# Paced head loads and an expert stage with row tiles, in a Mamba tower with a mixture of experts on eight cores

**Profiler page.** One profiled execution on the slowest core, in us unless ns is written; L12 is line 12 of the kernel. 1 busy time (PEld: TensorE's weight loads), 2 busy tenths in 40 slices (PEclk: granted clock), 3 DMA queues, 4 the chain that ended last, 5 costly groups with the idle time before them and its releaser, 6 DMA issues.

```text
span 141.6 us, 2510 instructions; the slowest of 8 cores (138.6 to 141.6 us)
## 1 busy us (share of the span) xinstructions
PE 123.0 (87%) x869; PEld 88.5 (62%) x869; DVE 81.2 (57%) x212; ACT 66.8 (47%) x199; POOL 54.1 (38%) x82
## 2 busy tenths in 40 slices
PE   7688298899899599899779989968999999999970
PEld 2257194788587389768568967747884444656640
DVE  5515007996463899546499934469975473212131
ACT  0304723981347688056498506749811174225201
POOL 0001127994015999111699802369950000000000
PEclk9999757999999999999999999999999999999996
DMA  3855996000007689999999999000000000000000
GB/s 87 228 138 114 223 264 166 5 2 2 0 0 192 151 244 281 269 234 223 238 237 225 241 238 229 18 2 5 0 0 0 0 5 0 0 0 0 5 0 14
DMA packets 5748, 15.15 MB, mean 107 GB/s; under 512 B 1412, under 2 KB 2880, under 8 KB 5736
## 3 DMA queue, kind: packets, MB, share of 16 engines
q1 hardware_dynamic: 4936, 14.61, 42.5%
q10 hardware_dynamic: 800, 0.38, 1.4%
HBM read 14.94 MB, written 0.05 MB: 106 GB/s over the span
## 4 chain that ended last, share of the span: by engine, by line
PE 65%; DVE 12%; DMA 10%; ACT 8%; issue 2%; SPq 1%; DVEq 0%
PE psY L443 16%; PE psY L569 6%; DMA inw_sb<-in_in_w_dram 6%; ACT dA L642 4%; PE psX L410 4%; DMA outw_sb<-in_out_w_dram 4%; PE psB L548 4%; PE psC L548 4%; PE psY L492 4%; PE psO L453 3%; PE psB L368 3%; PE psX L383 3%; PE psB L410 3%; DVE acc L755 2%; PE psC L341 2%; PE psB L364 2%
## 5 line engine op out<-in xcount | busy, mean ns | idle before, releaser
L443 PE MATMUL psY<-hs,ident 128*128 128x192 f32 x128 | 23.9, 337 | 0.0
L996 POOL TENSOR_TENSOR hs<-hs,Cb 128x384 f32<-128x384 f32 x24 | 23.3, 993 | 0.0
L443 PEld LDWEIGHTS psY<-hs,ident 128*128 128x128 f32 x128 | 20.3, 189 | 2.1 <-DVE hs L809 0.7
L642 ACT ACTIVATE dA<-dt,na_sb 128x60 f32<-128x60 f32 x72 | 17.9, 333 | 7.9 <-DVE dt L780 7.9
L492 PE MATMUL psY<-zeros 128*128 128x512 bf16 x66 | 19.2, 428 | 1.0 <-DVE zeros L847 1.0
L987 POOL TENSOR_TENSOR dtA<-dt,na_sb 128x384 f32<-128x384 f32 x20 | 16.4, 843 | 0.3
L671 ACT ACTIVATE lnv<-mv,eps_col 64x1 f32<-64x1 f32 x6 | 1.8, 297 | 26.9 <-DVE mv L822 26.9
L492 PEld LDWEIGHTS psY<-zeros 128*128 128x128 bf16 x66 | 6.8, 109 | 8.4 <-issue 3.0
L800 DVE TENSOR_TENSOR_SCAN hs<-dA,psZ 128x384 f32<-128x384 f32 x12 | 11.3, 943 | 0.4
L800 DVE TENSOR_TENSOR_SCAN hs<-dA,psX 128x384 f32<-128x384 f32 x12 | 11.2, 937 | 0.0
L648 ACT ACTIVATE dA<-dtA 128x360 f32<-128x360 f32 x20 | 9.5, 497 | 2.5 <-POOL dtA L987 2.3
(11 more groups left out here) (151 smaller groups left out, 220.6 us busy)
## 6 DMA issues: line engine op xcount, KB each, us to landing
wi_sb<-in_wi_dram SPq DMA_DIRECT2D x8, 576.0 KB, 18.7
wo_sb<-in_wo_dram SPq DMA_DIRECT2D x8, 576.0 KB, 21.3
inw_sb<-in_in_w_dram SPq DMA_DIRECT2D x3, 576.0 KB, 7.4
outw_sb<-in_out_w_dram SPq DMA_DIRECT2D x4, 288.0 KB
xpw_sb<-in_xp_w_dram SPq DMA_DIRECT2D x4, 192.0 KB
tokw_sb<-in_tok_w_dram SPq DMA_DIRECT2D x2, 288.0 KB, 6.4
inw_sb<-in_in_w_dram SPq DMA_DIRECT2D x2, 288.0 KB, 8.0
pat_sb<-in_patches_dram ACTq DMA_DIRECT2D x1, 192.0 KB, 3.9
```

The costliest lines, as they stand in the source:

```text
L443: mm = pe.matmul(y_in, ident[:, :], by_state(unit(hs, i), i)[:, :, n, :], start=False, stop=last, skip_group_check=True)
L642: a = act.activation(seqs(by_state(unit(dA, i), i)[:, c, n, :])[:, :, 1:T], seqs(dt[:, c, :])[:, :, 1:T], ACT.Exp, scale=na_sb[:, l, c, U0 ...
L996: pool.tensor_tensor(by_state(unit(hs, i), i), by_state(unit(hs, i), i), Cb[:, m0:m0 + n, :].unsqueeze(1).to_broadcast([128, C, n, NTOK]), ...
```

**Starting point.**

- device time, median of 3 runs: 144.17 us (143.56 to 144.76)
- profiled execution, own time: 143.41 us
- its span, slowest core: 141.6 us (cores 138.6 to 141.6)
- TensorE matmuls (PE), busy: 123.0 us, 87%
- VectorE (DVE), busy: 81.2 us, 57%
- ScalarE (ACT), busy: 66.8 us, 47%
- GpSimd (POOL), busy: 54.1 us, 38%

**Computes.**

```python
h = patches @ tok_W.T + tok_b                       # 768 -> 192
x = h
for l in range(4):                                  # four Mamba layers
    xin, z = split(x @ in_w[l].T)                   # 192 -> 2 x 384
    xc = silu(causal_conv4(xin) + conv_b[l])
    dt, Bs, Cs = split(xc @ xp_w[l].T)              # 12, 16, 16
    dt = softplus(dt @ dt_w[l].T + dt_b[l])
    s = scan(exp(dt * -exp(A_log[l])), dt * xc * Bs)   # 16 states, 16 steps
    y = (sum(s * Cs) + xc * Dp[l]) * silu(z)
    x = layernorm(y @ out_w[l].T) * ln_g[l] + ln_b[l] + x
h = layernorm(h + x)
w, idx = softmax_top2(h @ Wr.T)
up = gelu(h @ Wi[e].T + bi[e])                      # 192 -> 768, every expert
out = sum_of_top2(w * (up @ Wo[e].T + bo[e]))       # 768 -> 192
return layernorm(h + out)
```

**Change tried.** The first loads are put in an order with waits between them: the second group of loads is issued only when the patches have landed, others when the halves of the patch weights have. The patches, the layer-0 x-projection weights and the layer-0 output weights get semaphores of their own. Fillers are added: 12 for 9 at the start, one before the first transposes, two before the first input projection. In the expert stage the 192 input rows become 128 and 64; the last 64 columns of the tokens are transposed twice, onto partitions 0 to 63 and 64 to 127, and the two halves of the hidden width use one copy each, as row tiles of 64. The bias is repeated over 64 partitions by a DMA and added by VectorE, which writes SBUF for GELU to read. TensorE runs the stages of a pair whole, in another order.

```diff
-BUSY = dict(tok=9, x_proj=0, broadcasts=5, norm=5, in_proj=1, hT=15, logits=4)
+BUSY = dict(tok=12, tok_T=1, in_first=2, x_proj=0, broadcasts=5, norm=5, in_proj=1, hT=15, logits=4)
...
-        wi_sb = sb("wi_sb", [DK + 1, E, 2, F])
+        wia_sb = sb("wia_sb", [DA, E, F])
+        wib_sb = sb("wib_sb", [2 * DB, E, HALF])
+        bi_sb = sb("bi_sb", [128, PAIRS, F])
...
                 for half in range(2):
                     js = slice(half * PC // 2, (half + 1) * PC // 2)
                     sp.dma_start(tokw_sb[:, js, :], tok_w[:, js, :]).then_inc(ld_tok[half], 16)
-                sp.dma_start(sm_sb[:, :, :, :], smalls).then_inc(ld_sm, 16)
+                sp.wait_ge(ld_pat, 16)
                 for l in range(LAYERS):
                     if l >= 2:
                         sp.wait_ge(z_mm, l - 1)
                     if l == 0:
-                        for o in range(2):
-                            sp.dma_start(inw_sb[:, 0, :, o * DI:(o + 1) * DI],
-                                         in_w[0][:, :, o * DI:(o + 1) * DI]).then_inc((ld_in[0], ld_gate)[o], 16)
+                        sp.dma_start(inw_sb[:, 0, :, 0:DI], in_w[0][:, :, 0:DI]).then_inc(ld_in[0], 16)
+                        sp.wait_ge(ld_tok[0], 16)
+                        sp.dma_start(xpw_sb[:, 0, :, :], xp_w[0]).then_inc(ld_xp, 16)
+                        sp.dma_start(dtw_sb[:, 0, :], dt_w[0]).then_inc(ld_xp, 16)
+                        sp.wait_ge(ld_tok[1], 16)
+                        sp.dma_start(inw_sb[:, 0, :, DI:2 * DI], in_w[0][:, :, DI:2 * DI]).then_inc(ld_gate, 16)
                         sp.wait_ge(ld_in[0], 16)
                     else:
                         sp.dma_start(inw_sb[:, l % 2, :, :], in_w[l]).then_inc(ld_in[l], 16)
-                    sp.dma_start(xpw_sb[:, l, :, :], xp_w[l]).then_inc(ld_lay[l], 16)
-                    sp.dma_start(dtw_sb[:, l, :], dt_w[l]).then_inc(ld_lay[l], 16)
+                        sp.dma_start(xpw_sb[:, l, :, :], xp_w[l]).then_inc(ld_lay[l], 16)
+                        sp.dma_start(dtw_sb[:, l, :], dt_w[l]).then_inc(ld_lay[l], 16)
                     sp.dma_start(outw_sb[:, l, :, :], out_w[l]).then_inc(ld_lay[l], 16)
                 sp.dma_start(iota_sb[:, :], iota8).then_inc(ld_ffn, 16)
...
-                sp.dma_start(wi_sb[DK:DK + 1, :, 1, :], bi).then_inc(ld_ffn, 16)
+                for o in range(2):
+                    sp.dma_start(bi_sb[o * NTOK:(o + 1) * NTOK, :, :],
+                                 bi.rearrange("x (q o) f -> x q o f", o=2)[:, :, o, :].to_broadcast([NTOK, PAIRS, F])
+                                 ).then_inc(ld_ffn, 16)
                 for p in range(PAIRS):
                     for e in (2 * p, 2 * p + 1):
-                        sp.dma_start(wi_sb[0:DK, e, :, :], wi[e]).then_inc(ld_exp[p], 16)
+                        sp.dma_start(wia_sb[0:DK, e, :], wi[e][:, 0, :]).then_inc(ld_exp[p], 16)
+                        sp.dma_start(wia_sb[DK:DA, e, :], wi[e][0:DA - DK, 1, :]).then_inc(ld_exp[p], 16)
+                        for half in range(2):
+                            sp.dma_start(wib_sb[half * DB:(half + 1) * DB, e, :],
+                                         wi[e][DA - DK:DK, 1, half * HALF:(half + 1) * HALF]).then_inc(ld_exp[p], 16)
                         sp.dma_start(wo_sb[:, e, :, :], wo[e]).then_inc(ld_exp[p], 16)
...
-                        pe.wait_ge(ld_tok[half], (LDTOK, 16)[half])
+                        if half == 0:
+                            pe.wait_ge(ld_pat, 16)
+                        pe.wait_ge(ld_tok[half], 16)
                         for j in range(half * PC // 2, (half + 1) * PC // 2):
...
+                    keep_busy(BUSY["tok_T"])
...
                 def out_proj(l):
+                    if l == 0:
+                        pe.wait_ge(ld_lay[0], 16)
...
                 tok()
+                keep_busy(BUSY["in_first"])
                 for l in range(LAYERS):
...
                     in_proj_conv(l)
                     in_proj_gate(l)
-                    pe.wait_ge(ld_lay[l], LDLAY)
+                    if l == 0:
+                        pe.wait_ge(ld_xp, 32)
+                    else:
+                        pe.wait_ge(ld_lay[l], LDLAY)
...
-                for k in range(2):
-                    mm = pe.transpose(psO[0:DK, 256 + k * NTOK:256 + (k + 1) * NTOK], hpad[0:NTOK, k * DK:(k + 1) * DK],
-                                      ident[0:NTOK, 0:NTOK])
-                mm.then_inc(hT_mm, 1)
+                pe.transpose(psO[:, 256:256 + NTOK], hpad[0:NTOK, 0:DA], ident[0:NTOK, 0:NTOK])
+                pe.wait_ge(h_done, 2)
+                pe.transpose(psO[:, 256 + NTOK:256 + 2 * NTOK], hpad[0:NTOK, DA:D + DB],
+                             ident[0:NTOK, 0:NTOK]).then_inc(hT_mm, 1)
...
-                    mm = pe.matmul(psO[:, 256:256 + E], hT[0:DK, k, :], wr_sb[:, k, :], start=(k == 0), stop=(k == 1))
-                mm.then_inc(logit_mm, 1)
-                def up_proj(p, half):
-                    if half == 0:
-                        pe.wait_ge(ld_exp[p], LDEXP)
+                pe.matmul(psO[:, 256:256 + E], hT[:, 0, :], wra_sb[:, :], start=True, stop=False)
+                pe.matmul(psO[:, 256:256 + E], hT[0:DB, 1, :], wrb_sb[:, :], start=False, stop=True).then_inc(logit_mm, 1)
+                def up_rest(p):
+                    pe.wait_ge(ld_exp[p], LDEXP)
                     if p >= 2:
-                        pe.wait_ge(gelu_done, 2 * (p - 2) + half + 1)
-                    for k in range(2):
-                        rows = DK + k
-                        for o in range(2):
-                            mm = pe.matmul(up_bank[p % 2][half][o * NTOK:(o + 1) * NTOK, 0:HALF],
-                                           hT[0:rows, k, 0:NTOK],
-                                           wi_sb[0:rows, 2 * p + o, k, half * HALF:(half + 1) * HALF],
-                                           start=(k == 0), stop=(k == 1), skip_group_check=True)
+                        pe.wait_ge(biased, 2 * (p - 2) + 2)
+                    for o in range(2):
+                        for half in range(2):
+                            rows = slice(half * DB, (half + 1) * DB)
+                            pe.matmul(up_bank[p % 2][half][o * NTOK:(o + 1) * NTOK, 0:HALF], hT[rows, 1, 0:NTOK],
+                                      wib_sb[rows, 2 * p + o, :], start=True, stop=False, skip_group_check=True)
+                def up_main(p, half):
+                    for o in range(2):
+                        mm = pe.matmul(up_bank[p % 2][half][o * NTOK:(o + 1) * NTOK, 0:HALF], hT[:, 0, 0:NTOK],
+                                       wia_sb[:, 2 * p + o, half * HALF:(half + 1) * HALF], start=False, stop=True,
+                                       skip_group_check=True)
                     mm.then_inc(up_mm, 1)
...
-                halves(up_proj, 0)
+                up_proj(0)
+                up_proj(1)
                 pe.wait_ge(gate_done, 1)
                 pe.transpose(psO[0:E, 320:320 + NTOK], gate[0:NTOK, :], ident[0:NTOK, 0:NTOK]).then_inc(gateT_mm, 1)
-                halves(up_proj, 1)
                 halves(transposes, 0)
-                halves(up_proj, 2)
+                up_proj(2)
+                halves(transposes, 1)
                 halves(down_proj, 0)
                 gate_bias()
-                halves(transposes, 1)
-                halves(up_proj, 3)
-                for p in (1, 2):
-                    for half in range(2):
-                        down_proj(p, half)
-                        transposes(p + 1, half)
+                up_proj(3)
+                halves(transposes, 2)
+                halves(down_proj, 1)
+                halves(transposes, 3)
+                halves(down_proj, 2)
                 halves(down_proj, 3)
...
-                act.dma_start(pat_sb[:, :, :], patches).then_inc(ld_tok[0], 16)
+                act.dma_start(pat_sb[:, :, :], patches).then_inc(ld_pat, 16)
                 act.dma_start(ident[:, :], eye).then_inc(ld_eye, 16)
                 act.dma_start(tokb_sb[:, :], tok_b).then_inc(ld_tokb, 16)
+                act.preload_act_table_set("silu_and_others")
+                act.wait_ge(ld_pat, 16)
+                act.dma_start(sm_sb[:, :, :, :], smalls).then_inc(ld_sm, 16)
+                act.wait_ge(ld_tok[0], 16)
+                act.dma_start(alog_sb[:, :, :, :], a_log).then_inc(ld_alog, 16)
                 act.dma_start(lngb_sb[:, :, :, :], lngb).then_inc(ld_lngb, 16)
-                act.dma_start(alog_sb[:, :, :, :], a_log).then_inc(ld_alog, 16)
                 act.dma_start(selc[:, :], sel).then_inc(ld_sel, 16)
-                act.preload_act_table_set("silu_and_others")
...
-                    act.wait_ge(up_mm, 2 * p + half + 1)
+                    act.wait_ge(biased, 2 * p + half + 1)
                     if p >= 2:
                         act.wait_ge(gated, 2 * (p - 2) + half + 1)
```

(104 more changed lines are left out.)

**Effect.** Run time went down by 4.2%.

| | before | after |
|---|---|---|
| device time, median of 4 runs | 143.87 us (143.19 to 144.76) | 139.33 us (137.43 to 142.51) |
| ratio to before, 95% interval | | 0.9575 (0.9514 to 0.9635) |
| profiled execution, own time | 143.41 us | 137.43 us |
| its span, slowest core | 141.6 us | 135.6 us |

The kernel is faster, by 4.25% or 6.1 us (0.0425 of 143.87 us; 5.3 to 7.0 us by the interval). In two of the four runs of after two cores each had a lower granted clock (0.95 to 0.96) and took up to 140.4 us, which lifts its median, and the ratio leaves those runs out. Both profiled executions ended last on core 5, so their rows can be set side by side.

A forecast was written before the change was run, and what follows sets the result against it. The kernel was taken as a chain through all engines, TensorE busy 87% of the span, with the change acting at both ends. Sum: 144.2 - 4.2 - 3.1 = 136.9 us; range 135.0 to 139.5 us.

The forecast's parts named there:

- 4.2 us in the head: Start of the kernel: narrower wait, 3.0 us, plus first input projection brought forward, 1.2 us; together 4.2 us off.
- 3.1 us in the expert stage: End of the kernel: 2.7 us from up-projection slots, 0.6 us from down-projections, less 0.2 us for duplicated normalisation.
- the wait: First x-projection: waiting only for weights it reads leaves softplus bound by ScalarE's table load and rate work; 3.0 us off.
- the row tiles: Expert up-projection: three slots of 0.69 us instead of four on each of four pairs; 2.7 us saved if tiles overlap.
- the earlier projection: Head: patches and first weights loaded first, twelve fillers running into the patch matmuls; first input projection 1.2 us earlier.
- what whole stages give back: Expert down-projections: four halves took 1.12 us where half of 1.95 us would do; 0.15 us each, 0.6 us back.
- what does not matter: Expert stage: bias additions lie on VectorE, which has room; no time was charged for them.
- the case of late expert weights and 148 us: Expert loads, in smaller pieces behind 1.5 MB of repeated bias, land late: about 148 us; slower by over 1%, chance 0.04.

**Why the prediction was right, and where its steps were wrong.**

**The outcome.** The change was forecast to take 7.3 us off, 4.2 us in the head and 3.1 us in the expert stage, to 136.9 us in a range of 135.0 to 139.5 us. It took off 6.1 us (ratio 0.9575; 5.3 to 7.0 us). On the slowest core the trace gives 3.9 us to the head (dt of layer 0 from 23.24 to 19.36 us) and 2.1 us to the expert stage: 2.4 us in the stage itself, less 0.3 us ahead of it, where the second normalisation had been put at 0.2 us.

**The main cause.** Two thirds of the gain (3.9 of 6.0 us between the two traces) come from the first x-projection, the matmuls that make dt, B and C of layer 0: it no longer waits for output weights that it does not read, and TensorE reaches it at full clock. Nothing is won in the head without the narrower wait. With the wait for the output weights put back, and the new loads and fillers kept, the kernel took 0.9869 of the time of before, no better than with the whole old head (0.9874): on its slowest core the engine waited 3.50 us, and the dt projection then took 1.65 us for 0.93 us. The narrower wait alone, in the old kernel, gave 0.9804, that is 2.8 us (1.3 to 4.3 us), with four cores that reached the first projection only at 11.5 us or later; the slowest of them ran its patch matmuls and that projection at half speed. The fillers are the second part, at least where the loads are paced: with the old fillers put back the changed kernel took 0.9811, 3.4 us more; gaps before the projection lowered the granted clock to 0.50, and the gate half (which makes z) took 2.93 us for 1.60 us on five of eight cores. The other third is the expert stage, mostly the row tiles (2.0 us).

**Right: the wait.** The forecast was that softplus would be bound by ScalarE's rate work (the two activations that turn A_log into rates), 3.0 us earlier than before. Softplus moved from 19.99 to 17.07 us, 2.9 us, and started right behind that work, whose last activation began at 16.80 us for 16.65 us.

**Wrong: the earlier projection.** Loading the patches and first weights ahead of the rest, with fillers up to the patch matmuls, was to bring the first projection forward by 1.2 us. It moved 0.58 us on the slowest core, and over the eight cores the median start went from 9.4 to 9.6 us. On the slowest core the patches did not come earlier: they landed 5.3 us after their issue for 3.9 us, and the patch matmuls began at 6.33 us for 6.37 us. These matmuls took 2.13 us for 3.60 us, but most of that was lost again, because the projection's weights were issued only at 6.01 us for 2.12 us, and the projection waited for them. The gate half, which ScalarE needs before its table load, even moved from 12.60 to 13.12 us, since its weights are now issued behind three waits, at 7.94 us. So after the change the chain that ended last leads through the paced loads themselves (start us, us, load, or engine with tile and line):

```profile
0.73 5.26 DMA pat_sb<-in_patches_dram
...
7.94 5.14 DMA inw_sb<-in_in_w_dram
...
13.12 1.62 PE psZ L360 x12
```

Putting the old order of loads back left the time as it was (0.9580, 0.9492 to 0.9668). The pacing, the largest part of the diff in the head, is worth nothing that these runs can measure. With the old fillers it seems to do harm, in one trace each: paced, the median dt was 21.07 us and the latest 22.83 us, and unpaced, in the kernel with the narrower wait alone, 18.55 and 21.88 us.

**Not forecast: the clock behind the wait.** The head's forecast of 4.2 us came near the measured 3.9 us by luck: the 1.2 us above did not come that way, and what stood in for them is that from softplus to dt the core needed 3.25 us before and 2.29 us after, 0.96 us less. VectorE copies the result of the B and C projection out before it takes up its part of softplus, and that projection took 1.65 us before and 0.94 us after; the granted clock before was 0.68 from 15 to 18 us, most of which was the wait, and 0.50 from 18 to 21 us, where the projection began, and after it was 1.00; of the two levels the projection's 1.65 us is the 1.2 GHz one and 0.94 us the 2.4 GHz one. These two lines are stretches of before and after (start:end, length, busy time and number of instructions of PE, PEld, DVE, ACT and POOL, granted clock, DMA share, GB/s; PEld is TensorE's weight load):

```profile
15.00:18.00 3.00, 1.17 (x10) 0.97 (x11) 0.21 (x1) 1.97 (x3) 0.31 (x1) 0.68 0.93 219
```

```profile
15.00:18.00 3.00, 3.00 (x25) 2.32 (x23) 0.78 (x4) 2.88 (x7) 1.29 (x3) 1.00 1.01 243
```

TensorE is busy 1.17 us of the three before and all of them after.

**Right in kind, too large: the row tiles.** They were to save 0.69 us a pair, one of four equal slots; they saved 0.49 us (2.74 to 2.25 us), 2.0 us in all for 2.7 us. The overlap itself is shown: with both remainders on the same row tile they took 1.44 us for 0.81 us, and the stage 2.5 us more. The Trainium skill, page "TensorEngine Tiling (Array Packing)", section Key Properties, says that different tiles can load weights and multiply in parallel; the trace agrees, with 0.81 us for four remainders. What was missed is that the slots are not equal once groups of 64 and of 128 rows alternate: in the run with one row tile four slots, as many as before, took 1.44 and 1.44 us, 2.88 us for 2.74 us; that is 0.14 us where 0.20 us are missing. The same section says that changing the tiling mode drains TensorE; that would fit the 0.14 us, but no run here shows the drain by itself, so the cause of the 0.14 us stays open.

**Wrong: what whole stages give back.** Down-projections by halves were to give back 0.15 us four times. A down-projection that follows transposes does start 0.15 us late, but whole or half (2.10 us for 1.95 us). The change has three such starts for four, so 0.16 us came back (8.44 to 8.28 us), not 0.6 us. Transposes done for a whole pair gave another 0.30 us (0.81 us for 0.96 us, on two of four pairs), which was not in the sum. The three parts, 2.0, 0.16 and 0.30 us, make up the stage's 2.4 us.

**Right: what does not matter.** VectorE's additions of the bias lie off the chain of waits. The expert loads, cut smaller and larger in all, have ended by 91 us, and the expert stage begins at 109.5 us, so the case of late expert weights and 148 us did not come near.

**What to carry to other kernels.**

Give every consumer a semaphore that covers only what it reads, and look at the trace of every core: the slowest sets the time, and a late load can cost twice, once as a wait and once as half clock in the work behind it. Where loads are spread out, the gaps between them have to be filled as well, or the clock takes back what was won (here the old fillers cost 3.4 us, and the old order of loads nothing that could be measured). Do not count array slots as equal when the shape changes between them: 0.69 us became 0.72 and 0.81 us here.

**What the runs showed of the hardware that was not expected.**

The same program differs between cores mostly in its first 20 us: dt of layer 0 came between 20.12 and 23.24 us on the cores before, and from there to the normalisation ahead of the expert stage 87.7 to 87.8 us passed on five of them, and 88.1 to 88.8 us on the others. In the kernel before, the patch matmuls of core 5 took 3.60 us at a granted clock of 1.00 in the records, and with the narrower wait alone those of core 7 took 4.34 us, again at 1.00, while the same matmuls took 2.13 us after: in these two traces the durations of the first 10 us show up to half speed where the clock's record does not.
